# Causal mask, softmax scale and sign moved from TensorE and GpSimd into VectorE's row maximum, and another loop order for the probabilities' high half

## What was changed

The mask matmul and its identity weights are dropped. The mask becomes a bfloat16 tile of 128 x 512, zero but for its last 128 columns, and VectorE's row maximum becomes one instruction with two inputs and two results: it writes (scores + mask)·(-scale) back over the scores in PSUM and takes the row minimum of that as the exponential's bias. GpSimd's multiplication is gone, ScalarE waits for VectorE directly and uses the scale -1. GpSimd keeps the wait, which spaces its other work. The reciprocal and its scaling by 4096 stay on VectorE as they were. The high half of the probabilities is computed with the loops over (64-column half, 128-column tile, 64 columns) where they were (tile, 128 columns); the memory written is the same.

```diff
-        maskb = es.enter_context(nc.sbuf_tensor("maskb", [P, P], bf16))
+        maskw = es.enter_context(nc.sbuf_tensor("maskw", [P, L], bf16))
...
-            def bias(G, g):
-
-                pool.wait_ge(s_max, G + 1)
-                k = g & 3
-                pool.tensor_tensor(NB[:, k:k + 1], NEGM[:, k:k + 1], sc_exp, ALU.mult).then_inc(s_bias, 1)
...
             def pair(i, j, first=False, last=False, prep=None, ahead=None):
-                G = 8 * i
                 for g in range(8):
-                    bias(G + g, g)
+                    pool.wait_ge(s_max, 8 * i + g + 1)
...
             def exps(G, g):
                 k = g & 3
                 n = (k + 1) * P
-                act.wait_ge(s_bias, G + 1)
+                act.wait_ge(s_max, G + 1)
                 if not (G < 4):
                     act.wait_ge(s_lo, G - 3)
-                act.activation(pf(k), banks[S_BANKS[G % 3]][:, 0:n], ACT.Exp, bias=NB[:, k:k + 1], scale=sc_exp,
+                act.activation(pf(k), banks[S_BANKS[G % 3]][:, 0:n], ACT.Exp, bias=NB[:, k:k + 1], scale=-1.0,
                                accum_out=SUM[:, k:k + 1]).then_inc(s_exp, 1)
...
-                own(dve.tensor_scalar(sc_exp, uk, amx[:, 3:4], 1.0 / math.sqrt(DN + DR), ALU.mult, ALU.mult))
+                own(dve.tensor_scalar(nsc_exp, uk, amx[:, 3:4], -1.0 / math.sqrt(DN + DR), ALU.mult, ALU.mult))
...
             def row_max(G, g):
 
-                n = ((g & 3) + 1) * P
+                k = g & 3
+                n = (k + 1) * P
+                sc = banks[S_BANKS[G % 3]][:, 0:n]
                 dve.wait_ge(s_mm, G + 1)
-                dve.tensor_reduce(NEGM[:, (g & 3):(g & 3) + 1], banks[S_BANKS[G % 3]][:, 0:n], AX.X, ALU.max,
-                                  negate=True).then_inc(s_max, 1)
+                dve.tensor_tensor_reduce(out=sc, in0=sc, in1=maskw[:, L - n:L], scale=nsc_exp, scalar=3.0e38,
+                                         op0=ALU.add, op1=ALU.min, accum_out=NB[:, k:k + 1]).then_inc(s_max, 1)
...
-                dve.tensor_scalar(ph_part(k, 0), pf(k).rearrange("p (t c) -> p t c", c=P), R4[:, k:k + 1], None,
+                dve.tensor_scalar(ph(k).rearrange("p (t l w c) -> p w t l c", l=2, w=2, c=P // 2)[:, :, :, 0, :],
+                                  pf(k).rearrange("p (t w c) -> p w t c", w=2, c=P // 2), R4[:, k:k + 1], None,
                                   ALU.mult).then_inc(s_hi, 1)
...
                 pe.matmul(bank[:, 0:n], qr(j, h, q, P), kr(bp, 0, 0, n), start=False, stop=False)
-                pe.matmul(bank[:, 0:n], qr(j, 2, q, P), kr(bp, 1 + h, 0, n), start=False, stop=False)
-                pe.matmul(bank[:, q:n], identb[:, :], maskb[:, :], start=False, stop=True).then_inc(s_mm, 1)
+                pe.matmul(bank[:, 0:n], qr(j, 2, q, P), kr(bp, 1 + h, 0, n), start=False, stop=True).then_inc(s_mm, 1)
```

More of the change, by code:

```diff
@@ L66, in decoder_layer @@
         uk = scal[:, 23:24]
-        sc_exp = scal[:, 24:25]
+        nsc_exp = scal[:, 24:25]
         sc_y = scal[:, 25:26]
@@ L132, in decoder_layer @@
         small = take(40)
-        NEGM, NB, SUM, RC, R4 = (small[:, 20 + 4 * k:24 + 4 * k] for k in range(5))
+        NB, SUM, RC, R4 = (small[:, 20 + 4 * k:24 + 4 * k] for k in range(4))
         rstd = small[:, 10:11]
@@ L175, in decoder_layer @@
         srq_pow = sem("srq_pow")
-        s_mm, s_max, s_bias, s_exp, s_rc, s_hi, s_lo = (
-            sem(n) for n in ("s_mm", "s_max", "s_bias", "s_exp", "s_rc", "s_hi", "s_lo"))
+        s_mm, s_max, s_exp, s_rc, s_hi, s_lo = (
+            sem(n) for n in ("s_mm", "s_max", "s_exp", "s_rc", "s_hi", "s_lo"))
         pt_in = [sem(f"pt_in{k}") for k in range(TB)]
@@ L1080, in _ @@
                 pool.memset(t[:, :], 0.0).then_inc(const_made, 1)
-            pool.memset(maskb[:, :], 0.0).then_inc(const_made, 1)
+            pool.memset(maskw[:, :], 0.0).then_inc(const_made, 1)
             pool.memset(KN[:, P + DR:2 * P + DR], 0.0).then_inc(const_made, 1)
@@ L1086, in _ @@
                                    pattern=[[-1, P]], channel_multiplier=1).then_inc(const_made, 1)
-            pool.affine_select(out=maskb[:, :], in_=maskb[:, :], compare_op=ALU.is_ge, fill=-1e30, base=0,
+            pool.affine_select(out=maskw[:, L - P:L], in_=maskw[:, L - P:L], compare_op=ALU.is_ge, fill=-1e30, base=0,
                                pattern=[[-1, P]], channel_multiplier=1).then_inc(const_made, 1)
```

## What the kernel has to compute

```python
q = jnp.concatenate([q_nope, q_rope], axis=-1)
k = jnp.concatenate([k_nope, k_rope], axis=-1)
scale = 1.0 / math.sqrt(DN + DR)
scores = jnp.einsum('blhd,bmhd->bhlm', q, k) * scale
mask = jnp.tril(jnp.ones((L, L), bool))
scores = jnp.where(mask[None, None], scores, jnp.array(-1e+30, scores.dtype))
attn = jax.nn.softmax(scores, axis=-1)
out = jnp.einsum('bhlm,bmhd->blhd', attn, v)
```

## Where the time went without the edit

| | before |
|---|---|
| time, median of 3 runs | 1162.6 us (1161.85 to 1163.06) |
| the profiled execution: time / span | 1160.96 us / 1159.1 us |
| TensorE matmul, busy | 967.6 us (83%) |
| VectorE, busy | 956.4 us (83%) |
| ScalarE, busy | 667.0 us (58%) |
| GpSimd, busy | 296.2 us (26%) |
| chain that ended last, by engine | PE 39%, DVE 31%, ACT 12%, issue 8%, POOL 5%, DMA 4% |
| row maximum, L1561 (256 of them) | 123.9 us busy, mean 484 ns |
| scaling of the maximum on GpSimd, L1103 (256) | 51.2 us busy, mean 201 ns |
| mask matmul, L1946 (256) | 56.3 us busy, mean 220 ns |

### Its profile

One profiled execution on the slowest core, in us unless ns is written; L12 is line 12 of the kernel. 1 busy time (PEld: TensorE's weight loads), 2 busy tenths in 40 slices (PEclk: granted clock), 3 DMA queues, 4 the chain that ended last, 5 costly groups with the idle time before them and its releaser, 6 DMA issues.

```text
span 1159.1 us, 18267 instructions
## 1 busy us (share of the span) xinstructions
PE 967.6 (83%) x5878; PEld 558.1 (48%) x5896; DVE 956.4 (83%) x2645; ACT 667.0 (58%) x1437; POOL 296.2 (26%) x524
## 2 busy tenths in 40 slices
PE   0446667889999999999999999999978655559997
PEld 0234434455555555555555555555545444435553
DVE  4767749999989988989989988888868898857886
ACT  1446547667567566657656656666513675753442
POOL 1036533233223223223223223222100113221211
PEclk9759779999999999999999999999989888769998
DMA  9300004444434437344447433336363530002333
GB/s 349 144 1 1 10 8 86 93 77 85 91 66 85 92 70 151 82 78 84 84 78 155 72 69 69 66 71 130 70 214 106 150 102 8 1 0 37 86 79 91
DMA packets 247663, 98.23 MB, mean 85 GB/s; under 512 B 221832, under 2 KB 233096, under 8 KB 247056
## 3 DMA queue, kind: packets, MB, share of 16 engines
q1 hardware_dynamic: 247568, 97.06, 37.2%
HBM read 36.06 MB, written 7.34 MB: 37 GB/s over the span
## 4 chain that ended last, share of the span: by engine, by line
PE 39%; DVE 31%; ACT 12%; issue 8%; POOL 5%; DMA 4%; SPq 0%; DVEq 0%; ACTq 0%; POOLq 0%
PE bank L1973 8%; PE bank L1902 5%; PE bank L1923 4%; PE bank L1958 4%; PE bank L1875 4%; ACT arena L1283 3%; ACT arena L1295 3%; DVE arena L731 2%; DVE arena L1578 2%; DVE arena L813 2%; DVE arena L733 2%; DVE arena L1585 2%; ACT arena L1264 2%; DVE arena L697 2%; DMA arena<-arena 2%
## 5 line engine op out<-in xcount | busy, mean ns | idle before, releaser
L1264 ACT ACTIVATE arena<-bank,arena,scal 128x128 f32<-128x128 f32 (+3 forms) x256 | 157.9, 617 | 120.9 <-POOL arena L1103 120.0
L1973 PE MATMUL bank<-arena 128*128 128x512 f16 x768 | 178.7, 380 | 1.9 <-DVE arena L1611 1.9
L1585 DVE SCALAR_TENSOR_TENSOR arena<-arena 128x128 f16<-128x128 f32 (+3 forms) x256 | 141.2, 552 | 9.1
L1578 DVE TENSOR_SCALAR arena<-arena 128x128 f16<-128x128 f32 (+3 forms) x256 | 134.4, 525 | 7.6 <-DVE arena L1570 0.6
L1103 POOL TENSOR_TENSOR arena<-arena,scal 128x1 f32<-128x1 f32 x256 | 51.2, 201 | 343.5 <-DVE arena L1561 342.1
L1923 PE MATMUL bank<-arena 128*128 128x512 f16 x576 | 136.3, 382 | 0.0
L1561 DVE TENSOR_REDUCE arena<-bank 128x1 f32<-128x128 f32 (+3 forms) x256 | 123.9, 484 | 6.3 <-PE bank L1946 5.2
L1958 PE MATMUL bank<-arena 128*128 128x512 f16 (+3 forms) x768 | 116.3, 302 | 12.0 <-DMA arena<-arena 5.7
L1973 PEld LDWEIGHTS bank<-arena 128*128 128x128 f16 x768 | 72.9, 98 | 80.7 <-issue 3.9
L1958 PEld LDWEIGHTS bank<-arena 128*128 128x128 f16 x768 | 70.9, 98 | 65.0 <-issue 19.5
L1941 PE MATMUL bank<-arena 128*128 128x128 f16 (+3 forms) x256 | 77.0, 301 | 13.5 <-DVE arena L1473 5.0
(11 more groups left out here) (201 smaller groups left out, 2002.2 us busy)
## 6 DMA issues: line engine op xcount, KB each, us to landing
arena<-arena SPq DMA_TRANSPOSE x308, 2.8
arena<-in_L_attn_w_qb SPq DMA_DIRECT2D x1, 4608.0 KB, 21.8
arena<-in_x SPq DMA_DIRECT2D x4, 1024.0 KB, 7.0
arena<-in_L_attn_w_o SPq DMA_DIRECT2D x1, 4096.0 KB, 32.1
arena<-in_fside_BxS2xS SPq DMA_DIRECT2D x4, 1024.0 KB, 8.8
arena<-in_L_ffn_w SPq DMA_DIRECT2D x8, 512.0 KB, 7.5
out<-arena SPq DMA_DIRECT2D x16, 256.0 KB, 2.4
arena<-in_x SPq DMA_DIRECT2D x12, 256.0 KB, 3.3
```

The source lines that it names most:

```text
L1264: act.activation(pf(k), banks[S_BANKS[G % 3]][:, 0:n], ACT.Exp, bias=NB[:, k:k + 1], scale=sc_exp, accum_out=SUM[:, k:k + 1]).then_inc(s_e ...
L1578: dve.tensor_scalar(ph_part(k, 0), pf(k).rearrange("p (t c) -> p t c", c=P), R4[:, k:k + 1], None, ALU.mult).then_inc(s_hi, 1)
L1585: dve.scalar_tensor_tensor(out=ph_part(k, 1), in0=pf(k).rearrange("p (t c) -> p t c", c=P), scalar=R4[:, k:k + 1], in1=ph_part(k, 0), op0= ...
L1973: last = pe.matmul(banks[Y_BANK][:, :], ot(gp, a, k, (q & 3) * P, P), wo(b, gp * GH + k), start=(k == 0 and n == 0), stop=(k == GH - 1 and ...
```

## Measured

The edit saved 0.71% of the run time.

The changed kernel takes 1153.48 us (median of 4 runs, 1151.95 to 1153.92) where the kernel before takes 1162.22 us beside it: ratio 0.9929, 95% interval 0.9913 to 0.9945, so 8.2 us (0.7%) less by the ratio; the two medians differ by 8.7. A second comparison on another chip gave 0.9932 (0.9915 to 0.9949). The forecast was 1152 us within 1139 to 1172.

What follows compares the result with a forecast made beforehand. The prediction took TensorE to bound the attention stage, VectorE close behind: 14 us off TensorE, perhaps a third given back by VectorE, plus a little for the shorter way to the exponential, made 10 us, so 1152 us, range 1139 to 1172.

Steps and rivals of the forecast that it cites:

- GpSimd's step between maximum and exponential: GpSimd's 256 small multiplications go, some 0.3 us of latency per block, mostly hidden by three banks: 0 to 3 us.
- TensorE saves 14 us: Attention stage: dropping 256 mask matmuls at about 0.055 us each gives back about 14 us on TensorE.
- The fused instruction costs VectorE 60 to 70 ns more per block: VectorE's row maximum, 686 ns at 512 columns, was to take 60 to 70 ns more per block, 16 us in all.
- The new loop order pays 12 us back: VectorE's high half of 384 columns was to fall from 612 to about 420 ns, giving 12 us.
- The sum: 14 us off TensorE, perhaps a third given back by VectorE, plus a little for the exponential: 10 us, so 1152 us.
- the shorter way to the exponential: Between row maximum and exponential, without GpSimd's multiplication: counted as a little gain in the total.
- The strong way to the other side: Fused instruction costs 200 ns more at every width, 51 us; VectorE becomes the bound, about 1175 us; chance of slower 0.22.
- TensorE is the bound, VectorE close behind: Attention stage: TensorE busy 149 of 150 us, taken as the bound, VectorE 132 to 137.

## Review

### Why the prediction was right

The kernel went from 1162.2 to 1153.5 us. The main cause is that TensorE is rid of 14 us of mask matmuls while VectorE, the other engine that limits the attention stage, gets back from the new loop order 12 of the 17 us that the fused instruction adds to it. Each of the two is needed: with the old loop order the changed kernel takes 1161.56 us, ratio 1.000, and with the mask matmuls put back on TensorE it takes 1160.01 us, ratio 0.9988. GpSimd's step between maximum and exponential, which is gone, carries up to 4 us more.

- **TensorE saves 14 us.** I took TensorE as the bound and let two thirds of that show. The work saved was right in size (a start distance of 0.055 us, 256 times), but the share was too high: putting the matmuls back costs 6.9 us, and leaving the mask out of the old kernel gains 5.1. The rest came back as waiting; TensorE's busy time in the stretch 300 to 750 us fell from 445.2 to 439.6 us. This is the mis-sized term: 9 us counted, 5 to 7 measured.
- **The fused instruction costs VectorE 60 to 70 ns more per block.** It measured 753 against 686 ns at 512 columns and 352 against 283 ns at 128, so 67 and 69 ns. I had taken the price from the nearest instruction with two inputs, 747 ns. Its accumulator read, listed with 142 ns, starts together with the next instruction and added nothing visible: the instruction behind the row maximum starts 0.07 us later than before, 0.27 us after it where it was 0.20 at 128 columns. With the plain reduction in its place the kernel takes 1146.18 us, so the 17 us cost about 8, with 4 us of doubt either way.
- **The new loop order pays 12 us back.** 612 ns became 419 at 384 columns; I had said 420. I let these 12 us cancel most of the fused instruction's 16, and so they did: the order is worth 8.2 us in the changed kernel (4.2 us when it is put into the old kernel alone), the fused instruction costs about 8.
- **GpSimd's step between maximum and exponential counted 0 to 3 us.** Put back, it costs 4.1 us (1157.21 us), known to about 2 us, so the top of my range or a little more. TensorE's matmuls then stand 3.6 us for the exponential three blocks earlier where they stood 0.4, which is most of it.
- **The sum** was 10 us and the measured gain 8.2. Two errors met: too much from TensorE (9 us counted, 5 to 7 measured), too little from the shorter way to the exponential (about 1 us counted, 4 measured). That the total came so near is in part luck. The parts do not add up exactly either: 6.9 and 8.2 and 4.1, less 8, is 11 us, since each was taken back alone.
- **The strong way to the other side** asked for 200 ns more per fused instruction and about 1175 us. The price was 67 ns. But VectorE had as little room as that rival said: one more small operation per block on VectorE, 49 us, makes the changed kernel 1189.31 us, 37.8 us slower than without it.

"TensorE is the bound, VectorE close behind", the premise of the forecast, was too simple. The same 12 us of VectorE's time are worth 4.2 us in the old kernel and 8.2 us in the new one; 49 us more cost 37.8 us, 49 us less gain 12 us and then TensorE is full (446.7 of 450 us busy). What a microsecond on one of the two is worth depends on how full the other is. These slopes, and TensorE's growing wait for VectorE (5.5 us before the change, 12.2 after it, at the product with the values), are what shows that the two bind in turn; which blocks of a pair are bound by which was not worked out. The slope of the last step is a little too flat: with the scaling by 4096 left out, VectorE's high halves took longer (485, 591 and 528 ns against 458, 544 and 499 at 128, 256 and 512 columns), 6.6 us in all, so that it was relieved by less than 49 us.

### What to carry to other kernels

Where two engines are both about 90% busy or more in a stage, neither need be "the" bound. In this kernel a third to a half of what was saved on TensorE showed (0.7 once VectorE was relieved), and from a quarter to three quarters of what was saved or added on VectorE; half is a fair first estimate, and it pays to look for a way to relieve the other engine in the same change. Listed busy time understates a VectorE that runs chains of small dependent operations, since the gaps between them are not in it. And a small operation that sits between two others in a tight chain should not go to an engine whose order holds long operations: moved to GpSimd, at the one place that was tried, 0.19 us per block made this kernel 31 us slower.

### What the runs showed of the hardware

- One instruction with two inputs, a scale, a full output and a row minimum costs as much as a plain two-input one: 753 ns at 512 columns in PSUM, against 751 ns for the two-input low half in SBUF.
- VectorE's one-input fp32 instruction on SBUF, 384 columns: 419 ns with an outermost loop of two on both sides, 611 ns with a source in one run and a destination in three tiles.
- While GpSimd runs one of its 512-column operations on SBUF, that same fast VectorE instruction is held up. Timeline of the changed kernel, start, duration, what:

```profile
656.39 1.26 POOL L1108 TENSOR_TENSOR arena<-arena 128x512 f32<-128x512 f32 x1 [1.60 <-DVE arena L1556]
656.98 0.75 DVE L1573 TENSOR_SCALAR arena<-arena 128x128 f16<-128x128 f32 x1
...
658.80 1.16 POOL L1113 TENSOR_TENSOR arena<-arena 128x512 f16<-128x512 f32 x1 [1.15 <-DVE arena L1556]
658.97 1.14 DVE L1573 TENSOR_SCALAR arena<-arena 128x256 f16<-128x256 f32 x1
```

  The 128-column form takes 0.75 us here and 0.29 us elsewhere, the 256-column form 1.14 and 0.35 us; both end within 0.2 us of GpSimd's end (657.73 and 657.65, 660.11 and 659.96). An instruction that reads PSUM and SBUF is not held up: at 656.38 us, beside the same GpSimd operation, one of 512 columns took its usual 0.68 us. One with two inputs in SBUF is: in the kernel without the factor 4096 a low half of 128 columns took 1.24 us, where it takes 0.35 otherwise:

```profile
687.49 1.31 POOL L1108 TENSOR_TENSOR arena<-arena 128x512 f32<-128x512 f32 x1 [0.17 <-POOL arena L1102]
...
687.71 1.24 DVE L1579 SCALAR_TENSOR_TENSOR arena<-arena 128x128 f16<-128x128 f32 x1
```

  The Trainium skill, "GPSIMD Engine Reference", section "1. Specifications", lists GpSimd's SBUF interfaces as shared with VectorE, with contention for VectorE instructions in a mode that uses two ports or with two SBUF inputs; the trace agrees on both.
- Without GpSimd's small multiplications its long operations start at other moments, and the 128-column high half went from 426 to 458 ns on average, the 256-column one from 575 to 544; 64 of each, the two changes cancel to within 0.1 us. With the step put back they read 425 and 579 ns.
